# Rebuilding the stage ahead of a selective scan, and moving weight splits behind it, in a two-layer gated block

**Profile.** The page is one execution under the profiler, slowest core; times in us unless marked ns, Lnnn a source line. Parts: engine busy times, 40 slices in busy tenths (PEclk is TensorE's granted clock), DMA queues, the critical chain, the costliest instruction groups (busy, mean ns, idle before and its releaser), DMA issues.

```text
span 445.5 us, 6262 instructions; the slowest of 8 cores (438.0 to 445.5 us)
## 1 busy us (share of the span) xinstructions
PE 379.9 (85%) x2236; PEld 315.0 (71%) x2236; DVE 312.6 (70%) x486; ACT 254.9 (57%) x398; POOL 275.7 (62%) x181
## 2 busy tenths in 40 slices
PE   4698576677756988989999999999999799399997
PEld 1234464455533877968889999999897599399995
DVE  1689999999996453568567776777576647944443
ACT  3446467777772344566568678787576646144410
POOL 1365399999942177893767768888764227255540
PEclk9885869999997899999999999999999989788888
DMA  8938600000001416532153622321400030334301
GB/s 195 305 112 252 198 1 0 1 1 0 1 1 46 166 72 202 162 109 73 47 213 94 216 71 74 93 73 49 190 0 1 1 142 23 121 141 155 130 1 48
DMA packets 9104, 42.09 MB, mean 94 GB/s; under 512 B 976, under 2 KB 1104, under 8 KB 7408
## 3 DMA queue, kind: packets, MB, share of 16 engines
q1 hardware_dynamic: 9072, 41.68, 29.0%
HBM read 41.12 MB, written 0.56 MB: 94 GB/s over the span
## 4 chain that ended last, share of the span: by engine, by line
PE 47%; DVE 25%; POOL 8%; issue 7%; ACT 6%; DMA 4%; SPq 1%; DVEq 0%; ACTq 0%; POOLq 0%
PE bank L369 19%; DVE state L1047 12%; PE bank L1674 9%; PE bank L1559 5%; DMA f_raw<-ffn_w 4%; PE bank L1611 4%; POOL f_w L511 3%; PE bank L1590 3%; POOL f_raw L505 2%; PE bank L1484 2%; ACT f_w L648 2%; ACT bank L710 2%; PE bank L1533 1%; DVE u L984 1%; PE bank L354 1%
## 5 line engine op out<-in xcount | busy, mean ns | idle before, releaser
L548 POOL TENSOR_TENSOR drive<-du,Brow 128x1024 f32<-128x1024 f32 x30 | 69.6, 2359 | 9.8 <-DVE drive L1040 7.7
L1047 DVE TENSOR_TENSOR_SCAN state<-bank,drive 128x512 f32<-128x512 f32 x64 | 73.0, 1190 | 0.0
L596 POOL TENSOR_TENSOR e_w<-e_raw,e_w 128x2048 fp32r<-128x2048 f32 (+1 forms) x9 | 40.8, 4531 | 35.9 <-ACT e_w L863 35.9
L1674 PE MATMUL bank<-e_xT,e_w 128*128 128x256 f32 x384 | 52.3, 301 | 0.1
L1674 PEld LDWEIGHTS bank<-e_xT,e_w 128*128 128x128 f32 x384 | 51.6, 213 | 1.0 <-ACT e_xT L754 0.3
L710 ACT ACTIVATE bank<-delta,aneg 128x512 f32<-128x512 f32 x64 | 43.9, 689 | 12.0 <-DVE state L1047 10.4
L397 POOL TENSOR_TENSOR c_w<-c_raw,c_w 128x1024 fp32r<-128x1024 f32 (+1 forms) x24 | 48.8, 2033 | 0.0
L1453 PE MATMUL bank<-ident,state 128*128 128x128 f32 x128 | 19.2, 298 | 27.5 <-DVE state L1047 27.5
L1453 PEld LDWEIGHTS bank<-ident,state 128*128 128x128 f32 x128 | 15.1, 151 | 35.0 <-DVE state L1047 35.0
L1484 PE MATMUL bank<-f_xT,f_w 128*128 128x256 f32 x264 | 35.1, 290 | 5.5 <-POOL f_w L511 5.5
L1484 PEld LDWEIGHTS bank<-f_xT,f_w 128*128 128x128 f32 x264 | 32.9, 194 | 9.4 <-POOL f_w L511 8.2
(11 more groups left out here) (190 smaller groups left out, 888.5 us busy)
## 6 DMA issues: line engine op xcount, KB each, us to landing
e_raw<-expert_w SPq DMA_DIRECT2D x8, 1536.0 KB, 8.4
f_raw<-ffn_w SPq DMA_DIRECT2D x11, 768.0 KB, 5.1
c_raw<-attn_w SPq DMA_DIRECT2D x16, 512.0 KB, 3.7
Brow<-B_rows SPq DMA_DIRECT2D x4, 1024.0 KB, 11.9
c_raw<-attn_w SPq DMA_DIRECT2D x8, 256.0 KB, 3.3
v_w_first<-value_w SPq DMA_DIRECT2D x1, 1536.0 KB, 16.8
state<-x_gate SPq DMA_DIRECT2D x1, 1024.0 KB, 10.5
ctx_all<-ctxT SPq DMA_DIRECT2D x2, 256.0 KB, 3.8
```

The costliest lines, as they stand in the source:

```text
L548: nc.gpsimd.tensor_tensor(drive[:, n % 2, two], du[:, two, :], bc(Brow[:, n, :].unsqueeze(1), [P, 2, S]), ALU.mult).then_inc(a_drive_pool, 1)
L596: nc.gpsimd.tensor_tensor(e_w[e % E_SPLIT][:, 1, first:last], e_raw[:, e % E_RAW, first:last], e_w[e % E_SPLIT][:, 0, first:last].bitcast( ...
L1047: nc.vector.tensor_tensor_scan(state[:, n % 2, t], bank[at % DECAY_BANKS][:, :], drive[:, n % 2, t], 0.0, ALU.mult, ALU.add).then_inc(a_sc ...
L1674: last = nc.tensor.matmul(bank[4 + 2 * (e % 2) + which][:, i * T:(i + 1) * T], e_w[e % E_SPLIT][:, w, which, k * EI + i * P:k * EI + (i + ...
```

**Old kernel.**

| what | value |
|---|---|
| measured time, median of 3 runs | 446.94 us (446.02 to 448.14) |
| span of the profiled execution, slowest core (core 3) | 445.5 us |
| spans of the eight cores | 438.0 to 445.5 us |
| busy PE / DVE / ACT / POOL | 85% / 70% / 57% / 62% |
| scans, DVE L1047, 64 of 128x512 | 73.0 us, mean 1190 ns |
| drives, POOL L548, 30 of 128x1024 | 69.6 us, mean 2359 ns |
| decays, ACT L710, 64 of 128x512 | 43.9 us, mean 689 ns |
| first convolution's three taps, DVE L984 from 12.04 | 2.33 us |
| last projection product ends (PE L1377, 8.11 + 8.19) | 16.3 us |
| table load, ACT, each | 1.28 us |

**Reference program.**

```python
# layer 0: selective scan; DI = 512 channels, DS = 16 states, DR = 16
x = einsum('ed,bld->bel', in_proj_w, ctx)
u = silu(causal_depthwise_conv4(x, conv_w) + conv_b)
x_dbl = einsum('ke,bel->bkl', x_proj_w, u)            # 48 rows: dt_lo 16, B 16, C 16
delta = softplus(einsum('er,brl->bel', dt_proj_w, dt_lo) + dt_proj_b)
A = -exp(A_log)
state = state * exp(delta_t * A) + (delta_t * u_t) * B_t   # for each t
y_t = sum_n state * C_t
y = (y + D * u) * silu(z)                              # z: layernorm of x, turned
x = x + tanh(g_xattn[0]) * y
# layer 0 network: 1408 wide, weights scaled per row
out = (silu(g @ gate_w.T * gate_s) * (g @ up_w.T * up_s)) @ down_w.T * down_s
x = x + tanh(g_ffn[0]) * out
# layer 1: 16-head cross attention (heads of 128) to the context, then 8 routed experts
```

**Patch.** The softplus becomes one ScalarE activation (function Softplus, bias added inside), read from the PSUM bank of the dt product. The projection's loop over the two halves of the contraction is now the outer one. The B row of state 0 is spread by a TensorE product with a matrix that picks row 16 of xdbl; the other rows still come by DMA, now in chunks of 2, 2, 4, 4, 4. The loads and splits of the first two weight blocks of the network move behind the scans (loads behind those of B), together with the third; the GpSimd norm step of the network comes after the first two splits. Copies of C and of the gate move between the decays of state 0. The diff is cut to its core.

```diff
-RELU_ACT = 2
 PE_CONV = 3
 PROJECTED = (0, 1, 3, 2)
-CONVOLVED = (0, 1, 3, 2)
+CONVOLVED = (0, 3, 1, 2)
 DECAY_BANKS = 3
 TURN_BANK = 6
 SUM_BANK = 4
 FFN_ORDER = (1, 0)
-B_CHUNK = 4
+B_CHUNKS = ((0, 2), (2, 4), (4, 8), (8, 12), (12, 16))
+B_OF = {n: i for i, (at, to) in enumerate(B_CHUNKS) for n in range(at, to)}
...
-    soft_e, soft_w, soft_r = drive[:, 0], drive[:, 1], state[:, 1]
...
             sp.dma_start(small[:, :], small_in).then_inc(small_loaded, 16)
+            sp.dma_start(dtw[:, :], dtT).then_inc(dtw_loaded, 16)
...
-            sp.dma_start(dtw[:, :], dtT).then_inc(dtw_loaded, 16)
...
-            sp.dma_start(ds_gain[:, :], down_s.partition_broadcast(P)).then_inc(ds_loaded, 16)
-            load_ffn(0)
-            load_ffn(1)
             sp.dma_start(v_w_first[:, :, :], value_w[:, 0:V_FIRST, :]).then_inc(a_vw_loaded, 16)
             sp.dma_start(v_w_last[:, :, :], value_w[:, V_FIRST:NP, :]).then_inc(a_vw_loaded, 16)
-            sp.dma_start(x[:, :, :], x_own.rearrange("(j p) d -> p j d", p=P)).then_inc(x_loaded, 16)
             sp.wait_ge(a_xdbl, 1)
             sp.dma_start(B_rows, xdbl[DR:DR + NS, :]).then_inc(a_Bout, 16)
             sp.wait_ge(a_Bout, 16)
-            for i in range(NS // B_CHUNK):
-                chunk = slice(i * B_CHUNK, (i + 1) * B_CHUNK)
+            for i, (at, to) in enumerate(B_CHUNKS):
+                chunk = slice(at, to)
                 sp.dma_start(Brow[:, chunk, :].rearrange("p n s -> p (n s)"),
                              B_rows[chunk, :].rearrange("n s -> (n s)").partition_broadcast(P)).then_inc(a_B[i], 16)
-            for t in range(F_RAW, F_SPLIT):
+            sp.dma_start(x[:, :, :], x_own.rearrange("(j p) d -> p j d", p=P)).then_inc(x_loaded, 16)
+            sp.dma_start(ds_gain[:, :], down_s.partition_broadcast(P)).then_inc(ds_loaded, 16)
+            for t in range(F_SPLIT):
                 load_ffn(t)
...
-            pool.wait_ge(ds_loaded, 16)
-            pool.wait_ge(gains_ready, 1)
-            nc.gpsimd.tensor_scalar(ds_gain[:, :], ds_gain[:, :], gains[:, 2:3], 1.0, ALU.mult, ALU.mult
-                                    ).then_inc(f_gain, 1)
-            pool.wait_ge(f_gain, 1)
...
-            ffn_scaled(0)
             before = xpad[:, PE_CONV, T:T + DC - 1]
             pool.wait_ge(a_xpad, PROJECTED.index(PE_CONV) + 1)
             nc.gpsimd.tensor_scalar(before, before, carry, 1.0, ALU.mult, ALU.mult).then_inc(a_cut_pool, 1)
-            ffn_scaled(1)
-            ffn_lo(0)
-            split_rest(nc.gpsimd, 0)
-            ffn_lo(1)
             pool.wait_ge(a_zveps, 1)
             nc.gpsimd.tensor_tensor(rstd[:, :], var_eps[:, :], minus_half[:, 0:ST], ALU.pow).then_inc(a_zrstd, 1)
             pool.wait_ge(a_xdps, 1)
             nc.gpsimd.tensor_scalar(u[:, :, 0:T], u[:, :, 0:T], carry, 1.0, ALU.mult, ALU.mult).then_inc(a_wiped, 1)
-            split_rest(nc.gpsimd, 1)
-            for t in range(ET):
-                pool.wait_ge(a_lost, t + 1)
-                pool.wait_ge(*((a_relu, t + 1) if t < RELU_ACT else (a_relu_act, t - RELU_ACT + 1)))
-                nc.gpsimd.tensor_tensor(soft_r[:, t, :], soft_r[:, t, :], soft_e[:, t, :], ALU.subtract).then_inc(a_rl, 1)
-            pool.wait_ge(a_rl, ET)
-            pool.wait_ge(a_ln, ET)
-            nc.gpsimd.tensor_tensor(delta[:, ET - 1, :], soft_w[:, ET - 1, :], soft_r[:, ET - 1, :], ALU.add
-                                    ).then_inc(a_delta_pool, 1)
-            pool.wait_ge(a_drive_dve, ET)
+            pool.wait_ge(a_du, ET)
             for n in range(1, NS):
-                pool.wait_ge(a_B[n // B_CHUNK], 16)
+                pool.wait_ge(a_B[B_OF[n]], 16)
...
+            pool.wait_ge(ds_loaded, 16)
+            pool.wait_ge(gains_ready, 1)
+            nc.gpsimd.tensor_scalar(ds_gain[:, :], ds_gain[:, :], gains[:, 2:3], 1.0, ALU.mult, ALU.mult
+                                    ).then_inc(f_gain, 1)
+            pool.wait_ge(f_gain, 1)
+            for t in range(F_RAW):
+                ffn_scaled(t)
+            for t in range(F_RAW):
+                ffn_lo(t)
+                split_rest(nc.gpsimd, t)
+            norm_pool(pool, fn, FFN_ORDER)
             for t in range(F_RAW, F_SPLIT):
                 ffn_scaled(t)
                 ffn_lo(t)
-            norm_pool(pool, fn, FFN_ORDER)
             ffn_scaled(F_SPLIT)
...
-            for i in range(3):
+            for i in range(ET):
                 projected(i)
-            convolved(0)
-            ffn_hi(0)
-            projected(3)
-            convolved(1)
-            ffn_hi(1)
-            convolved(3)
-            convolved(2)
-            nc.scalar.preload_act_table_set("natural_log_exp_and_others")
+            for t in CONVOLVED:
+                convolved(t)
+            nc.scalar.preload_act_table_set("softplus")
             act.wait_ge(a_xdps, 1)
             nc.scalar.activation(xdbl[:, :], bank[4][0:XD, :], ACT.Copy).then_inc(a_xdbl, 1)
-            def magnitude(t):
+            for t in range(ET):
                 act.wait_ge(a_dt, t + 1)
-                nc.scalar.activation(soft_e[:, t, :], bank[t][:, :], ACT.Abs, bias=one("dtb", t)).then_inc(a_abs, 1)
-            magnitude(0)
-            for t in range(ET):
-                if t + 1 < ET:
-                    magnitude(t + 1)
-                act.wait_ge(a_abs, t + 1)
-                nc.scalar.activation(soft_e[:, t, :], soft_e[:, t, :], ACT.Exp, scale=-1.0).then_inc(a_exp, 1)
-            act.wait_ge(a_xdTps, 1)
-            nc.scalar.activation(xdT[:, :, :], bank[5][:, 0:TT * XD].rearrange("p (j k) -> p j k", j=TT), ACT.Copy
-                                 ).then_inc(a_xdT, 1)
-            for t in range(ET):
-                act.wait_ge(a_one, t + 1)
-                act.wait_ge(a_lost, t + 1)
-                nc.scalar.activation(soft_w[:, t, :], soft_w[:, t, :], ACT.Ln).then_inc(a_ln, 1)
-                if t + RELU_ACT < ET:
-                    nc.scalar.activation(soft_r[:, t + RELU_ACT, :], bank[t + RELU_ACT][:, :], ACT.Relu,
-                                         bias=one("dtb", t + RELU_ACT)).then_inc(a_relu_act, 1)
-            for j in range(TT):
-                act.wait_ge(a_zT, j + 1)
-                nc.scalar.activation(zgate[:, j, :], bank[6 + j][:, :], ACT.Copy).then_inc(a_zgate, 1)
+                nc.scalar.activation(delta[:, t, :], bank[t][:, :], ACT.Softplus, bias=one("dtb", t)).then_inc(a_delta, 1)
+            nc.scalar.preload_act_table_set("exp_and_others")
             def decayed(n, t):
                 at = n * ET + t
                 if n == 0:
-                    delta_ready(act, t)
+                    act.wait_ge(a_delta, t + 1)
                 need(act, a_scan, at - DECAY_BANKS + 1)
                 nc.scalar.activation(bank[at % DECAY_BANKS][:, :], delta[:, t, :], ACT.Exp,
                                      scale=aneg[:, t * NS + n:t * NS + n + 1]).then_inc(a_decay, 1)
                                      ACT.Copy).then_inc(a_v, 1)
             act.wait_ge(a_neg, 1)
-            act.wait_ge(a_xdT, 1)
             for n in range(NS):
                 for t in range(ET):
                     decayed(n, t)
                     if n == 0 and t == 2:
+                        act.wait_ge(a_xdTps, 1)
+                        nc.scalar.activation(xdT[:, :, :], bank[5][:, 0:TT * XD].rearrange("p (j k) -> p j k", j=TT), ACT.Copy
+                                             ).then_inc(a_xdT, 1)
+                        for j in range(TT):
+                            act.wait_ge(a_zT, j + 1)
+                            nc.scalar.activation(zgate[:, j, :], bank[6 + j][:, :], ACT.Copy).then_inc(a_zgate, 1)
+                    if n == 1 and t == 0:
...
                         act.wait_ge(a_turn, 1)
                         nc.scalar.activation(ysc[:, 0, :], bank[TURN_BANK][:, :], ACT.Copy).then_inc(a_ysc, 1)
...
-            ffn_hi(2)
+            for t in range(F_SPLIT):
+                ffn_hi(t)
...
+            nc.vector.tensor_copy(row_pick[:, :], bc(ident[0:XD, DR:DR + 1], [XD, P])).then_inc(a_pick, 1)
...
-                if i == 1:
-                    gate_stats(0)
-            for t in range(1, ST):
+            for t in range(ST):
...
-            def without_one(t):
-                dve.wait_ge(a_one, t + 1)
-                nc.vector.scalar_tensor_tensor(soft_e[:, t, :], soft_w[:, t, :], -1.0, soft_e[:, t, :],
-                                               ALU.add, ALU.subtract).then_inc(a_lost, 1)
-            for t in range(RELU_ACT):
-                dve.wait_ge(a_abs, t + 1)
-                nc.vector.tensor_scalar(soft_r[:, t, :], bank[t][:, :], one("dtb", t), 0.0, ALU.add, ALU.max
-                                        ).then_inc(a_relu, 1)
-            for t in range(ET):
-                dve.wait_ge(a_exp, t + 1)
-                nc.vector.tensor_scalar(soft_w[:, t, :], soft_e[:, t, :], 1.0, None, ALU.add).then_inc(a_one, 1)
-                without_one(t)
```

(48 more changed lines are left out.)

**Forecast.** One chain bounds the kernel until the first scan at 51.87, then a full VectorE, some 5.1 us for each of 16 states. Terms -19 + 2 + 5 = -12 give 435.0 us, range 429 to 441.

**Outcome.** The kernel now needs 2.6% less time.

The changed kernel took 435.45 us (434.16 to 437.11) against 446.48 us for the kernel before on the same chip: a ratio of 0.9741, 95% interval 0.9698 to 0.9784. The first network product of layer 0 came at 132.6 us instead of 146.5 us (medians of the eight cores), so 13.9 us of the way were saved up to there. The kernel was measured once more, on another chip: 429.80 us against 444.51 us, a ratio of 0.9673 (0.9641 to 0.9705).

A forecast was written before the change was run, and what follows sets the result against it.

The forecast's parts named there:

- First scan 19 us earlier: Chain ahead of the scans: without split waits and with one-pass softplus, the first scan comes near 33 instead of 51.87.
- The second half of each projection is all that follows the second load: Projection ahead of the convolutions: only its second half remains after the second load; third convolution's end near 21, not 28.22.
- 2 us lost at the end of state 0: End of the first state's scans: about 2 us of the 19 lost to late gate copies and value and skip products.
- 5 us given back behind the scans: Between scans and network: moved splits and ScalarE's third split delay the turned input's copies by 5.2 us; later blocks follow.
- The delay of rstd: Network norm behind the scans: GpSimd's splits 0 and 1, two of 1.4 and two of 2.4, delay it about 3.5 us.
- The copy of the turned input: ScalarE behind the scans: the third split goes first, so these copies come near 150.5 instead of 145.32, 5.2 later.
- What could have made it slower: Softplus taking several passes, or late B rows plus eleven slowed network blocks: losses over 17 us, about 450 us; chance 0.03.

**Why the prediction was right, and where its steps missed.**

The main cause of the measured gain is the one-pass softplus. With it as the only change the kernel went from 444.33 to 435.11 us; with everything but it the kernel took 439.94 us where the full change took 429.80. From the copy of the 48-row product (xdbl) to the first scan it was 21.7 us and is 9.9, since four Softplus passes of 0.69 us, each behind its dt product, replace a relay of three engines, ScalarE, VectorE and GpSimd (the prediction says four), in which VectorE's correction steps took 1.64 us beside GpSimd's and 0.69 alone. The other 6.3 of the 18.1 us by which the first scan comes earlier lie ahead of that copy and come from the moved weight splits. A pass of Softplus costs what the Abs that it replaces cost, 0.69 us, and there were Exp, log and Relu passes besides. By the Trainium skill, "ScalarE: Activation LUTs", section "What ACT_TABLE_LOAD costs", an ACTIVATE runs through its elements at one rate whatever the function, and a table load takes about 1283 ns; the trace agrees with both, 0.69 us for Abs and for Softplus and 1.28 us for the load.

The forecast was 435 us, 429 to 441, as -19 ahead of the scans, +2 at the end of state 0 and +5 behind the scans. Measured: 435.45 us beside 446.48, and 429.80 beside 444.51 on a second chip. That the first lies within 0.5 us of the forecast is in part luck: the terms as traced are -18.1, 0 and +4.1, together -14.0, not -12, and the two gains are 11.0 and 14.7 us. The terms:

- **First scan 19 us earlier:** 18.1 in the profiled cores. The points on the way held within 1 us: end of the third convolution at 21.90 (forecast 21), xdbl 23.87 (23.3), fourth Softplus 29.64 (30), first scan 33.76 (33). The product that spreads the first B row was counted there as a cost of time on TensorE only. Its use was not seen: without it the kernel took 434.03 us, 4.2 more. It lets VectorE make the first drives from PSUM before the spread rows land, and out of GpSimd's way. TensorE's clock was not in the forecast either: in the profiled core it was granted 0.50 from the fourth dt product to the first scan, the lower of its two levels, and the row product took 2.04 us there, where one core of another execution, still at the full clock, took 1.09.
- **"The second half of each projection is all that follows the second load":** true, and of no use. The first projection copied out came 1.4 us later in the profiled cores (11.93 for 10.56), and VectorE's three convolutions, which start with it, with it. With the two halves of the contraction innermost again VectorE's last tap ended at 20.84 instead of 21.90, TensorE's own convolution at 20.59 instead of 18.89, and the time was 430.65 us. The early end of the convolutions comes from the missing splits: with the splits back ahead of the scans, and the halves still outermost, the last tap ended at 28.1 (median), as in the kernel before.
- **2 us lost at the end of state 0:** nothing was lost there. State 1's first scan came at 40.02 instead of 58.14, the same 18.1 us. The forecast names gate copies and value and skip products that now come late. But the skip products, 3.66 us before at a granted clock of 0.54, took 1.95 us here at 1.00 and ended before VectorE asked for them. By the end of the scans 17.7 of 18.1 us were left.
- **5 us given back behind the scans:** 4.1. From the last scan's end to the first network product it was 11.9 us and is 15.9. The delay of rstd, the factor of the network's norm, was put at 3.5 us and was 2.8; the splits that the forecast adds up, two of 1.4 and two of 2.4 us from 138.32 on, give 2.9. The copy of the turned input was put 5.2 us later and was 4.9, and the first product then followed it by 0.7 us instead of 1.5. The cause has two parts, of which the forecast had one: GpSimd's splits ahead of rstd were foreseen; that beside them the two updates of x on VectorE take 3.94 us instead of 1.41 was not.
- **What could have made it slower:** Softplus took one pass's time. The spread rows landed at 32.95, later than VectorE began its first drives (31.93), which no longer needed them. The eleven network blocks were not slowed: from the first network product to the end it was 298.6 us in the kernel before and 298.9 in the changed one.
- **The moved splits as a whole:** with splits and loads of the first two blocks back ahead of the scans the kernel took 433.98 us, 4.2 above the changed one. The move gains 7.9 us ahead of the scans, mainly because three taps take 2.33 us instead of 5.18 and no projection copy waits behind a split, and 4.1 of it come back behind them.

What stays open: the parts do not add up. Taken away one at a time, the softplus is worth 10.1 us, the moved splits 4.2 and the row product 4.2, together 18.5, where all of it is worth 14.7; the softplus alone brings 9.2. The two gains, 11.0 and 14.7 us, differ by less than the 5.9 us by which the stretch behind the first network product, with the same code, differed between a granted clock of 0.93 and one of 0.98. That the clock makes the difference of the gains is not shown, nor what sets the clock of a run. No run puts rstd ahead of the moved splits, so how the 4.1 us divide is read from the traces alone. No run isolates the smaller chunks of B, the later load of x or the new places of the copies.

**What to carry to other kernels.**

A chain that hands each tile through three engines costs its waits and the slowing of each step by its neighbours; what a single pass that reads PSUM directly is worth is read from the length of that chain, here 9 to 10 us of time, and not from the busy times it removes on three engines at once. Work that is pushed behind a stage returns at that stage's exit if it stands ahead of a small operation that everything waits for, here rstd in GpSimd's list: price both ends of the move. When VectorE must work beside GpSimd, look at where its operands lie before counting its time.

**What the hardware showed that was not expected.**

- VectorE operations with both inputs in SBUF stretch beside GpSimd: drives 3.44 us for two instead of 1.28, the updates of x 3.94 for two instead of 1.41, the three taps 5.17 instead of 2.33. With one input in PSUM they do not: a first drive from the bank took 0.67 us at 34.90, inside GpSimd's drives of 32.95 to 42.25, and the scans, which read a bank and a drive, took 1.21 us in the kernel before with GpSimd waiting (51.87) and averaged 1.2 us beside GpSimd's drives. The Trainium skill, "SBUF — State Buffer", section "Who interferes with whom", says that a VectorE instruction with two SBUF inputs contends with a GpSimd instruction that reads SBUF, and one with at most one SBUF input, outside the 2-port modes, does not. These rows agree.
- Identical code of some 300 us took 292.7 to 295.2 us on cores with a granted clock of 0.97 or 0.98 and 296.8 to 299.1 us on cores with 0.93 to 0.95. A change of 1% in a kernel that keeps TensorE busy has to be read from stages as well as from totals.
- The granted clock also moved the first scan. In one execution of one kernel the four dt products took 3.67 us on three cores at 1.00 and 4.54 to 5.35 us on the five where the clock fell to 0.50 while they ran; the first scans came at 30.9 to 31.1 and 32.2 to 34.4. TensorE had done the same list of products before. Between one core of each kind (30.86 and 34.44) the dt products make 1.7 us, the row product behind them 0.95 (2.04 for 1.09) and the earlier copy to xdbl 0.85. A difference of 3 us between two single cores there may be the clock's.
